# Lending a second tall step to GpSimd in a pairwise-interaction kernel on eight cores

## The chip, the cores and the metric

The kernel runs on all 8 cores of one Trainium2 chip. Each core computes 256 of the 2048 rows of the batch with the same program. The metric is the time on the device of the slowest core, in microseconds.

## The reference, cut to what matters

Each row of the batch looks up 32 embeddings of 64 numbers, one from each of 32 tables. Every pair (i, j) of the 32 fields has a 64 x 64 matrix of its own; z is the 496 bilinear products, and three dense layers follow.

```python
e = jnp.stack([tbl_0[ids[:, 0]], ..., tbl_31[ids[:, 31]]], axis=1)   # 2048, 32, 64
idx_i, idx_j = np.triu_indices(32, k=1)
left = jnp.einsum('bpd,pde->bpe', e[:, idx_i, :], W)                 # 496 pairs
z = jnp.sum(left * e[:, idx_j, :], axis=-1)
h = jnp.concatenate([z, dense_ctx], axis=1)                          # 2048, 512
h = jnp.maximum(h @ W_top1 + b_top1, 0.0)
h = jnp.maximum(h @ W_top2 + b_top2, 0.0)
y = h @ W_top3
```

## The kernel before, in words

Everything is float32. A core works in three phases.

**Gather.** GpSimd issues 64 indirect DMAs (line 297) that bring the rows of the tables; TensorE transposes them by pairs of fields into the two banks of `side` (line 437), and ScalarE copies the transposes to `x` (line 323). This lasts some 84 us. Meanwhile SP loads the weights.

**Steps.** The 496 pairs are cut into 62 steps, in the order of the list `STEPS`. A step is one set of matmuls that leaves 128 x 1024 "left" products in PSUM, and one multiplication of these with the right factors. There are 30 *flat* steps (batch along the partitions; steps 0, 2, 4, ... 58) and 32 *tall* steps (batch along the free axis; `("tall", n)` is step 2n + 1 for n up to 28). The product of a flat step is summed over 64 numbers by three engines: ScalarE adds up half of the pairs with an accumulator (`add_up`, line 330), GpSimd halves the other half twice (lines 306 and 309), and VectorE ends it with a reduce five steps later (`end_sums`, line 407). The product of a tall step is summed by TensorE with a selector matrix, two tall steps at a time (`sum_tall`, line 489, into bank 1 of `side`), five steps behind the second of them: `sum_tall(0)` is issued behind step 8 and sums tall 0 and tall 1, which are steps 1 and 3.

The multiplication of a step is one instruction of VectorE (line 395 flat, line 401 tall). Tall steps in the list `LENT` go another way: ScalarE copies the left products from PSUM to the SBUF buffer `lent` (`copy_left`, line 338, two buffers), and GpSimd multiplies (line 316). Before the change these are tall 0, 4, 8, 12, 16, 20 and 24, so steps 1, 9, 17, 25, 33, 41 and 49.

The left products stand in three places of PSUM (`left`) in turn. Step 3 (`SPARE_STEP`) is the exception: it stands in the spare place, the two banks of `side` that the transposes have left, and no later step waits for that place, except that `sum_tall(0)` writes there. TensorE begins step k when the product (or the copy) of the step that used its place is done: for step 5 that is the copy of step 1, for step 7 the product of step 4, for step 8 that of step 5.

Each engine has a program of its own and works strictly in the order of the steps. ScalarE issues `copy_left(k + 1)` ahead of `add_up(k)`. GpSimd goes through the steps in order and does the two adds of a flat step or the product of a lent one. VectorE does step k and then `end_sums(k - 5)`. TensorE does step k, and then, where it is due, a transpose of z or a `sum_tall`, which waits with `lent_ready` for as many lent products as there are up to the later of its two steps.

**Top.** When the steps are done, TensorE runs the three dense layers.

Of the kernel before, what the change touches and what calls it, by code (L numbers as in the profile page):

```python
# [70 lines left out]
NTALL, NFLAT = 2 * N_TALL, TB * len(FLAT_CELLS)  # L71
# [13 lines left out]
AT = {s: k for k, s in enumerate(STEPS)}  # L85
# [27 lines left out]

CAREFUL = 2

LENT = [AT["tall", n] for n in range(0, NTALL - 4, 4)]
H1_SLOT = (NSTEP - 5) % NLEFT


def lent_before(k):  # L120
    return sum(j < k for j in LENT)

# [16 lines left out]

assert LENT[-1] < NSTEP - 6  # L140

# [18 lines left out]
def build():  # L160
# [14 lines left out]
    with ExitStack() as ctx:  # L175
# [109 lines left out]
        def _(pool):  # L285
# [15 lines left out]
            for k in range(NSTEP):  # L301
                if STEPS[k][0] == "flat":
# [7 lines left out]
                                            ALU.add).then_inc(quartered, 1)  # L310
                elif k in LENT:
                    n = STEPS[k][1]
# [7 lines left out]
        def _(act):  # L320
# [12 lines left out]
            def copy_left(k):  # L333
                n = lent_before(k)
                act.wait_ge(left_done, k + 1)
                if n >= NLENTS:
                    act.wait_ge(lent_ready, n - NLENTS + 1)
                nc.scalar.activation(lent[:, n % NLENTS, :].rearrange("p (h c) -> p h c", h=2), left_at(k),  # L338
                                     ACT.Copy).then_inc(lent_copied, 1)

            for k in range(NSTEP):
                if k + 1 in LENT:
                    copy_left(k + 1)
# [24 lines left out]
        def _(dve):  # L368
# [28 lines left out]
            def multiply_tall(k):  # L397
                _, n = STEPS[k]
                if n >= NTALLS:
                    dve.wait_ge(tall_summed, (n - NTALLS) // TURN + 1)  # L400
                nc.vector.tensor_tensor(tall_products(n), left_at(k), tall_right(n), ALU.mult).then_inc(prod_ready, 1)  # L401
# [7 lines left out]
            for k in range(NSTEP):  # L409
                if k not in LENT:  # L410
                    dve.wait_ge(left_done, k + 1)  # L411
                if STEPS[k][0] == "flat":
                    multiply_flat(k)
                elif k not in LENT:
                    multiply_tall(k)
# [193 lines left out]
```

## Time and profile before

| what | us |
|---|---|
| median of 3 runs | 187.18 (187.06 to 187.4) |
| the profiled execution, time | 187.15 |
| the profiled execution, span of the slowest core (core 3) | 185.6 |
| VectorE busy on core 3 | 70.9 |
| ScalarE busy on core 3 | 78.4 |
| GpSimd busy on core 3 | 112.9, of which 60.6 are the 64 gathers |
| TensorE busy with matmuls on core 3 | 106.1 |

How to read it: the rows below give times in us from the start of a core's span. PE is TensorE, DVE VectorE, ACT ScalarE, POOL GpSimd. A row of the timeline has the start, the duration, the engine, the line of the kernel, the operation, the tiles (written <- read), their shapes, how many instructions are merged, and in brackets the idle time of the engine before it with what ended it. "Remote" there is a releaser that the trace doesn't show. Busy time of TensorE is modelled from its pipelined matmuls, and spans on GpSimd are rough.

### The profile page before, as it was taken

The page shows a single profiled execution, that of the slowest core. Times are in us where ns is not written, and L with a number is a line of the kernel's source. Part 1 is how long each engine was busy: PE and PEld are TensorE (multiplying, and loading weights), DVE is VectorE, ACT ScalarE, POOL GpSimd, SP SyncE. Part 2 cuts the span into 40 slices and gives each one's busy share as a digit, 9 for nine tenths or more (in the row PEclk, how much of TensorE's full clock was granted, in tenths as well). Part 3 has the DMA queues.
Part 4 walks back from the last instruction along what each step waited for, and adds up shares of the span by engine and source line. Part 5 has one row for each costly group of instructions (what it writes and reads, how often), then busy time and mean ns, then how long its engine had stood idle before and what let it go on. Part 6 is the DMA issues. An engine that isn't in the chain of part 4 may idle for free.

```text
span 185.6 us, 3051 instructions; the slowest of 8 cores (180.1 to 185.6 us)
## 1 busy us (share of the span) xinstructions
PE 106.1 (57%) x856; PEld 66.8 (36%) x856; DVE 70.9 (38%) x88; ACT 78.4 (42%) x528; POOL 112.9 (61%) x140
## 2 busy tenths in 40 slices
PE   0001111031111111114646999999999999999995
PEld 0000000010000000001524555555676778887682
DVE  0000000000000000000209898999999798978011
ACT  0022111021111111010009998989898989854111
POOL 4777777777877777840207695959595958622000
PEclk9999999999999999999999999999999999999999
DMA  4999999931111111110000000000000000000000
GB/s 35 265 303 319 332 317 312 321 113 28 28 28 26 23 28 30 28 21 0 0 0 4 0 2 5 0 0 2 4 0 4 2 7 0 5 0 0 4 0 0
DMA packets 5506, 12.04 MB, mean 65 GB/s; under 512 B 2161, under 2 KB 2162, under 8 KB 5362
## 3 DMA queue, kind: packets, MB, share of 16 engines
q1 hardware_dynamic: 3442, 9.76, 16.8%
q0 software_dynamic: 2048, 2.10, 5.8%
q8 instruction: 7, 0.11, 0.2%
q14 instruction: 9, 0.07, 0.1%
HBM read 11.85 MB, written 0.00 MB: 64 GB/s over the span
## 4 chain that ended last, share of the span: by engine, by line
another core or an unknown queue 51%; PE 44%; DVE 2%; issue 1%; ACT 0%; DVEq 0%; ACTq 0%
PE left L475 15%; PE left L462 12%; PE side L489 9%; PE left L508 4%; PE left L455 2%; PE left L553 2%; DVE flat L395 1%; DVE tall L401 1%; PE left L557 0%; PE side L503 0%; ACT h2T L363 0%; PE left L559 0%; ACT y_sb L365 0%; DVEq L411 0%
## 5 line engine op out<-in xcount | busy, mean ns | idle before, releaser
L395 DVE TENSOR_TENSOR flat<-left,rows 128x1024 f32<-128x1024 f32 x30 | 36.5, 1217 | 100.3 <-remote 95.9
L297 POOL DMA_INDIRECT rows<-tbl,ids_sb x64 | 60.6, 946 | 18.6 <-issue 17.0
L330 ACT ACTIVATE flat<-flat 128x64 f32<-128x64 f32 x240 | 57.5, 245 | 5.1 <-DVE flat L395 5.1
L437 PE MATMUL side<-ident,rows 128*128 128x128 f32 x32 | 14.3, 447 | 69.2 <-DMA rows<-tbl,ids_sb 48.5
L330 ACT ACTIVATION_READ_ACCUMULATOR flat<-flat 128x1 f32 x240 | 45.7, 191 | 0.0
L475 PE MATMUL left<-x,w 64*128 64x256 f32 x248 | 34.5, 399 | 7.1 <-DVE flat L395 4.0
L306 POOL TENSOR_TENSOR flat<-flat 128x256 f32<-128x256 f32 x30 | 21.9, 730 | 23.8 <-DVE flat L395 23.7
L323 ACT ACTIVATE x<-side 128x128 f32<-128x128 f32 x32 | 8.9, 277 | 60.8 <-PE side L437 39.5
L437 PEld LDWEIGHTS side<-ident,rows 128*128 128x128 f32 x32 | 5.8, 182 | 77.4 <-issue 77.4
L462 PE MATMUL left<-w,x 64*128 64x512 f32 (+2 forms) x192 | 31.4, 438 | 0.8 <-ACT x L323 0.7
L475 PEld LDWEIGHTS left<-x,w 64*128 64x128 f32 x248 | 23.2, 191 | 20.3 <-issue 18.7
L401 DVE TENSOR_TENSOR tall<-left,x 128x1024 f32<-128x1024 f32 x24 | 29.2, 1218 | 1.2 <-PE left L475 0.7
L316 POOL TENSOR_TENSOR tall<-lent,x 128x1024 f32<-128x1024 f32 x7 | 16.6, 2374 | 7.3 <-ACT lent L338 7.3
L462 PEld LDWEIGHTS left<-w,x 64*128 64x128 f32 x192 | 16.8, 192 | 4.3 <-issue 3.0
L489 PE MATMUL side<-tall,picks 128*32 128x256 f32 x256 | 16.9, 385 | 0.0
L309 POOL TENSOR_TENSOR flat<-flat 128x128 f32<-128x128 f32 x30 | 13.7, 457 | 4.6 <-POOL flat L306 0.5
L338 ACT ACTIVATE lent<-left 128x1024 f32<-128x1024 f32 x7 | 7.2, 1023 | 14.2 <-remote 13.2
L489 PEld LDWEIGHTS side<-tall,picks 128*32 128x32 f32 x256 | 6.8, 109 | 9.6 <-issue 6.4
L407 DVE TENSOR_REDUCE z<-flat 128x8 f32<-128x128 f32 x30 | 8.2, 276 | 0.0
L508 PE MATMUL left<-zT,w_sb 128*128 128x256 f32 x32 | 7.4, 386 | 0.0
L323 ACT ACT_TABLE_LOAD x1 | 1.3, 1283 | 13.0 <-issue 13.0
L508 PEld LDWEIGHTS left<-zT,w_sb 128*128 128x128 f32 x32 | 5.9, 190 | 1.5 <-issue 0.7
(31 smaller groups left out, 26.2 us busy)
## 6 DMA issues: line engine op xcount, KB each, us to landing
w<-w_cross SPq DMA_DIRECT2D x15, 512.0 KB, 6.8
rows<-tbl,ids_sb POOLq DMA_INDIRECT x64
w_sb<-w SPq DMA_DIRECT2D x1, 1024.0 KB
w_sb<-w SPq DMA_DIRECT2D x1, 512.0 KB
w_own_sb<-w_own SPq DMA_DIRECT2D x1, 256.0 KB
ids_sb<-ids SPq DMA_DIRECT2D x1, 32.0 KB, 1.8
z<-dense SPq DMA_DIRECT2D x1, 16.0 KB
w_sb<-w SPq DMA_DIRECT2D x1, 1.0 KB
```

The lines of the kernel that those rows point to most:

```text
L297: pool.indirect_dma_start(rows[:, t, f, :], None, tables[f], bass.IndirectOffsetOnAxis(ap=ids[:, t, f:f + 1], axis=0),).then_inc(rows_load ...
L306: nc.gpsimd.tensor_tensor(pairs[:, :, 0:D // 2], pairs[:, :, 0:D // 2], pairs[:, :, D // 2:D], ALU.add).then_inc(halved, 1)
L309: nc.gpsimd.tensor_tensor(pairs[:, :, 0:D // 4], pairs[:, :, 0:D // 4], pairs[:, :, D // 4:D // 2], ALU.add).then_inc(quartered, 1)
L316: nc.gpsimd.tensor_tensor(tall_products(n), lent[:, lent_before(k) % NLENTS, :].rearrange("p (h c) -> p h c", h=2), tall_right(n), ALU.mul ...
L330: last = nc.scalar.activation(pair, pair, ACT.Copy, accum_out=z[:, t, c, at + r:at + r + 1])
L395: nc.vector.tensor_tensor(out, factors, right, ALU.mult).then_inc(prod_ready, 1)
L401: nc.vector.tensor_tensor(tall_products(n), left_at(k), tall_right(n), ALU.mult).then_inc(prod_ready, 1)
L437: nc.tensor.transpose(x_ps[:, i % K1, :], pair, ident[:, :]).then_inc(x_in_psum, 1)
L462: last = nc.tensor.matmul(at[:, h, col:col + 2 * n * D], x[halves(h), m, t, :], w[halves(h), c, col:col + 2 * n * D], start=True, stop=True)
L475: last = nc.tensor.matmul(left_at(k)[:, h, u * ROWS:(u + 1) * ROWS], w[halves(h), i, col:col + P], x[halves(h), m, :, :].rearrange("p t n ...
L489: last = nc.tensor.matmul(sum_ps[32 * g:32 * (g + 1), :, :].rearrange("p t n -> p (t n)"), picks[:, 30 - 2 * s:62 - 2 * s], tall[:, i % NT ...
L508: got = nc.tensor.matmul(h1_ps[:, q, :], w1[:, c, q * P:(q + 1) * P], zT[:, c, :, :].rearrange("p t n -> p (t n)"), start=first and q % 2 ...
```

## The change

One line, the list of the steps that are lent. Tall 1, which is step 3 and has its left products in the spare place, is lent too, so the list is steps 1, 3, 9, 17, 25, 33, 41 and 49. Every engine's program asks the same list: VectorE leaves out one product (and the wait before it), ScalarE gets a copy ahead of `add_up(2)`, from the two banks of `side`, GpSimd gets a product between the adds of step 2 and those of step 4, and `sum_tall(0)` waits for two lent products and one product of VectorE fewer. The second buffer of `lent` is free for it.

```diff
-LENT = [AT["tall", n] for n in range(0, NTALL - 4, 4)]
+LENT = [AT["tall", n] for n in (0, 1, *range(4, NTALL - 4, 4))]
```

## Rows read from the trace of the kernel before

**Rows 1.** Cores: span and mean granted TensorE clock of each core.

```profile
core 0: 182.9 us, clock 1.000
core 1: 185.3 us, clock 0.999
...
core 3: 185.6 us, clock 0.999
...
core 5: 180.1 us, clock 1.000
```

**Rows 2.** Stretches, core 3: length, PE, PEld, DVE, ACT, POOL busy, clock, DMA, GB/s.

```profile
97.00:103.10 6.10, 4.22 (x28) 2.32 (x29) 5.96 (x7) 6.03 (x44) 4.58 (x5) 1.00 0.01 3
103.10:181.70 78.60, 78.60 (x769) 54.41 (x768) 63.27 (x80) 61.35 (x451) 45.60 (x61) 1.00 0.01 2
```

**Rows 3.** Timeline of TensorE, core 3: steps 1, 5, 6, 7, 8, sum.

```profile
89.76 2.08 PE L475 MATMUL left<-x,w 64*128 64x256 f32 x8 [3.43 <-DVE flat L395]
...
98.24 1.14 PE L475 MATMUL left<-x,w 64*128 64x256 f32 x8 [3.16 <-ACT lent L338]
99.18 1.05 PE L462 MATMUL left<-w,x 64*128 64x512 f32 x4
100.77 1.13 PE L475 MATMUL left<-x,w 64*128 64x256 f32 x8 [0.54 <-DVE flat L395]
102.01 1.13 PE L462 MATMUL left<-w,x 64*128 64x512 f32 x4
103.07 1.07 PE L489 MATMUL side<-tall,picks 128*32 128x256 f32 x16
```

**Rows 4.** Timeline of VectorE, core 3: products of steps 0, 2, 3, 4, 10.

```profile
88.29 1.23 DVE L395 TENSOR_TENSOR flat<-left,rows 128x1024 f32<-128x1024 f32 x1 [88.29 <-remote]
97.14 1.23 DVE L395 TENSOR_TENSOR flat<-left,rows 128x1024 f32<-128x1024 f32 x1 [7.63 <-remote]
98.28 1.21 DVE L401 TENSOR_TENSOR tall<-side,x 128x1024 f32<-128x1024 f32 x1
99.41 1.22 DVE L395 TENSOR_TENSOR flat<-left,rows 128x1024 f32<-128x1024 f32 x1
...
106.32 1.22 DVE L395 TENSOR_TENSOR flat<-left,rows 128x1024 f32<-128x1024 f32 x1 [0.59 <-PE left L462]
```

**Rows 5.** Timeline of ScalarE, core 3: copy of step 1, starts of `add_up(0)`, `add_up(2)`.

```profile
97.07 1.02 ACT L338 ACTIVATE lent<-left 128x1024 f32<-128x1024 f32 x1 [13.17 <-remote]
97.99 0.25 ACT L330 ACTIVATE flat<-flat 128x64 f32<-128x64 f32 x1
...
99.90 0.25 ACT L330 ACTIVATE flat<-flat 128x64 f32<-128x64 f32 x1
```

**Rows 6.** Timeline of GpSimd, core 3: product of step 1, adds of 2, 4.

```profile
98.24 2.36 POOL L316 TENSOR_TENSOR tall<-lent,x 128x1024 f32<-128x1024 f32 x1 [7.25 <-ACT lent L338]
100.56 0.72 POOL L306 TENSOR_TENSOR flat<-flat 128x256 f32<-128x256 f32 x1
...
101.84 0.73 POOL L306 TENSOR_TENSOR flat<-flat 128x256 f32<-128x256 f32 x1
```

**Rows 7.** Timeline of core 5: step 1 and 2, first sum.

```profile
91.19 2.36 POOL L316 TENSOR_TENSOR tall<-lent,x 128x1024 f32<-128x1024 f32 x1 [2.12 <-ACT lent L338]
91.74 1.23 DVE L395 TENSOR_TENSOR flat<-left,rows 128x1024 f32<-128x1024 f32 x1 [4.14 <-PE left L462]
...
93.50 0.74 POOL L306 TENSOR_TENSOR flat<-flat 128x256 f32<-128x256 f32 x1
...
97.79 1.07 PE L489 MATMUL side<-tall,picks 128*32 128x256 f32 x16
```

**Rows 8.** Timeline of core 0: adds of step 4, first sum.

```profile
98.90 0.72 POOL L306 TENSOR_TENSOR flat<-flat 128x256 f32<-128x256 f32 x1
...
100.58 1.07 PE L489 MATMUL side<-tall,picks 128*32 128x256 f32 x16
```

**Rows 9.** Groups by line, core 3: count | busy us, mean ns | idle before.

```profile
L316 POOL TENSOR_TENSOR tall<-lent,x 128x1024 f32<-128x1024 f32 x7 | 16.6, 2374 | 7.3 <-ACT lent L338 7.3
```

## The prediction

> **What bounds the kernel now.** I read four views, in this order. First the spans of the cores, because the metric is the slowest core: cores 3 and 1 need 185.6 and 185.3 us, core 0 182.9 and core 5 180.1 [rows 1]. The profiled execution took 187.15 us, so 1.55 us lie around the span of core 3; the median of the runs is 187.18, and I make the sum against 187.15. What happens on core 5 counts only if core 3 and core 1 lose more than 2 us against it.
>
> Second, the busy time of the engines in two stretches of core 3 [rows 2]. From 103.10 us on TensorE is busy 78.60 of 78.60 us up to 181.70, while VectorE has 15 us to spare and GpSimd 33. So from there TensorE alone sets the pace, and whatever VectorE saves there buys nothing. From 97.00 to 103.10 it is the other way round: VectorE is busy 5.96 of 6.10 us and TensorE 4.22. If the change is to gain, it must gain in these 6 us, by letting TensorE into its long stretch earlier.
>
> Third, these 6 us in order of time. TensorE computes steps 5, 6, 7 and 8 at 98.24, 99.18, 100.77 and 102.01 and then the first selector sum at 103.07 [rows 3]. It waits for the copy of step 1 (3.16 us) and for VectorE's products of steps 4 and 5, which it needs for places of steps 7 and 8. VectorE runs without a pause: step 2 at 97.14, step 3 (the one that the change takes away) at 98.28, step 4 at 99.41, step 5 after another 1.13 us, at 100.54 [rows 4]. ScalarE copies step 1 at 97.07, then adds up step 0 from 97.99 and step 2 from 99.90 [rows 5]. GpSimd multiplies step 1 at 98.24, then does the two adds of step 2 from 100.56 and those of step 4 from 101.84 [rows 6].
>
> The fourth view is the same stretch of cores 5 and 0, for comparison [rows 7, 8].
>
> **The change, part by part.** *VectorE loses the product of step 3.* Steps on VectorE follow each other at 1.13 us (98.28 to 99.41) [rows 4], so step 4 starts at 98.28 in place of 99.41. Step 5 needs the left product that TensorE begins at 98.24 and that takes 1.14 [rows 3], so it starts at about 99.45 in place of 100.54, and its end moves from 101.75 to about 100.7. TensorE can then begin step 7 right behind step 6, at about 100.1, and step 8 at about 101.0, and stands before the first sum at about 101.9 in place of 103.07. Taken alone this is a gain of 1.1 to 1.2 us, passed on in full because TensorE never idles afterwards [rows 2].
>
> *ScalarE gains a copy.* It is issued ahead of `add_up(2)`, so it starts at 99.90, where that begins now [rows 5], and takes the 1.02 us of the one before it [rows 5]: the copy is there at 100.92. The adding up behind it is late by about 0.9 us. It hides: VectorE needs that of step 2 only for step 10, four buffers on, at 106.32 [rows 4], and TensorE needs none of it until a batch of flat sums is transposed.
>
> *GpSimd gains a product.* Its queue is in the order of the steps: product of step 1, adds of step 2, product of step 3, adds of step 4. The product of step 1 ends at 98.24 + 2.36 = 100.60, the adds of step 2 fill 100.56 to 101.84 [rows 6]. The new product starts there (its copy has been ready for 0.9 us) and takes the 2.36 us of the one before it; the mean of seven is 2374 ns [rows 6, 9]. It ends at 101.84 + 2.36 = 104.20. Queued behind it are the adds of step 4, which move from 101.84 to 104.16 and end at about 105.5; VectorE's `end_sums(4)` then comes at about 105.6. That too hides, since the next thing on VectorE is step 10, at 106.32, which waits for TensorE already [rows 4].
>
> *TensorE gains a wait.* `sum_tall(0)` sums tall steps 0 and 1 together, that is steps 1 and 3, and now waits for two lent products in place of one. This is the term that decides. Queued behind the waiting instruction on TensorE are steps 9 to 61 and everything to the end, and every other engine waits for those. No row shows TensorE released by GpSimd, so I bound it: after ScalarE's copy it starts 0.15 us later (98.09 to 98.24), after VectorE's product 0.14 (100.63 to 100.77), and at the coldest start 0.24 (89.52 to 89.76, from VectorE's step 0) [rows 3, 4, 5]. Spans of GpSimd are rough; its queue moves on 0.04 before an instruction's end (100.56 against 100.60) [rows 6]. So the release lies between 0.10 and 0.26 us after 104.16 or 104.20; I take 0.14, the value of the two rows in the same stretch. The sum starts at 104.34, in place of 103.07.
>
> *The sum.* 104.34 - 103.07 = +1.27 us on core 3, with ends of +1.19 (104.26) and +1.39 (104.46). VectorE's saving of 1.1 us disappears entirely: TensorE merely stands idle for 2.4 us (101.9 to 104.34) before a sum that it used to start at once. Behind it TensorE has no idle time to make it up in [rows 2], so the end moves by the same amount: 187.15 + 1.27 = 188.42 us, from 188.34 to 188.54. Nothing new comes behind it: the lent step 9 then reaches GpSimd about as much later as TensorE itself is.
>
> The other cores do not overtake. On core 0 the adds of step 4 begin at 98.90 now, so the new product ends at 101.26 and the sum starts at about 101.4 against 100.58 [rows 8]: +0.8, to 183.7 us. On core 5 GpSimd starts step 1 at 91.19, 0.55 us before VectorE's step 2 at 91.74, where core 3 starts it 1.10 after (98.24 against 97.14) [rows 4, 6, 7]. There VectorE's step 2 and the adds of it are through by about 94.8, and the product ends at about 97.1, 0.65 us before the sum of now at 97.79 [rows 7]: the wait is covered, and the core gains some tenths. It is not the core that counts.
>
> A rule speaks for the change. The Trainium skill's page "Perfetto Trace Analysis", section "Optimization Strategies", says: "When the matmul engine is idle waiting for other engines to finish their work, optimize those engines that are blocking the critical path to keep the matmul engine going." By that rule the unloading of VectorE would give about 186.0 us; the sum above gives 188.4, because the work goes to a queue that ends later still.
>
> **The rivals.** *Faster, 186.0 us: VectorE's saving arrives.* TensorE enters its long stretch 1.1 to 1.2 us earlier. For it speaks that VectorE is the last to release TensorE at steps 7 and 8 [rows 3]. Against it: GpSimd would have to end the new product by about 101.8, so begin it 2.4 us earlier than its queue allows on core 3. The point from which it decides is when the copy of step 1 comes: on cores 1 and 3 it and VectorE's step 2 start together (97.07 and 97.14) after a long wait that the trace doesn't explain, on core 5 the product is even ahead. If that late start of cores 1 and 3 went away, core 0 would be the slowest at 183.7 + 1.55 = 185.3 us. Against that stands the steadiness of the runs (187.06 to 187.4), which a late start that comes and goes would not leave. Chance 0.12.
>
> *No change, 187.2 us: the delay is absorbed.* TensorE's busy time is modelled, and it could hold waits that the page doesn't show, which a later start would eat up. Against it stand 78.60 of 78.60 us and the sums' own waits, of which none shows idle time [rows 2]. The same time would come if step 3 stayed on VectorE in effect, but every engine's program asks the same list. Chance 0.08.
>
> *Slower still, 190.1 us: TensorE slows down after the new idle time.* The granted clock is 1.00 in both stretches (the 2.4 GHz level) [rows 2], but eight matmuls at 89.76, behind 3.43 us of idleness, took 2.08 us against 1.13 later [rows 3]. A stretch like that (89.76 to 93.18 for three steps' worth that later takes about half) would cost 1.7 us more: 188.4 + 1.7 = 190.1. Against it: after 3.16 us of idleness at 98.24 the same eight took 1.14 [rows 3], and the new idle time is 2.4. The Trainium skill's "TensorE: Matmul & The Clock Gate", section "HAM oscillation — how this bites in real kernels", says that waits between groups of matmuls can bring the array back to its lower clock; by it the time would be 190.1, and the row at 98.24 does not bear it out for a gap of this size. Chance 0.06.
>
> **How the numbers follow.** The forecast, the new wait on GpSimd at the first sum, has 0.74 and gives 188.4 us (188.3 to 188.6). About 0.2%, 0.4 us, is what a measurement of this kernel can tell from no change. Forecast and slow clock are slower: 0.80. Absorbed is the same: 0.08. Arriving is faster: 0.12. The range takes in the forecast with its bounds and the absorbed delay, and leaves out the faster case and the slow clock, together 0.18: 186.9 to 189.0.
>
> **What would show it.** Right: a TensorE row of the first sum on core 3 with about 2.4 us of idle time before it, released by GpSimd's `tall<-lent`, starting about 1.3 us later against VectorE's step 2 than now (7.20 in place of 5.93 us); steps 7 and 8 about 0.7 and 1.0 us earlier; eight lent products; core 5 a little shorter, core 0 a little longer. Wrong: the sum at 101.9 with no wait; GpSimd's product clearly shorter or longer than 2.36; cores 1 and 3 starting differently; matmul groups of about 2 us after the wait; or TensorE gaps after the sum that shrink.

## The result, and the profile after

The kernel with the change takes 189.99 us (median of 6, 188.28 to 190.25) against 187.29 us before; the ratio, estimated from all executions, is 1.0115, with a 95% interval of 1.0075 to 1.0155 (that of the two medians is 1.0144). It is slower, as forecast, but by more: +2.7 us between the medians, or +2.2 by the ratio, where +1.27 was forecast. The measured median lies outside the range of 186.9 to 189.0. It is close to the time of the third rival, the lower clock, at 190.1 us. A few executions of the runs below were in a slower state of the chip (190.7 to 204 us); ratios, counts and spans leave these out.

The cores of the profiled execution (190.25 us), span and mean granted clock:

```profile
core 0: 183.3 us, clock 1.000
core 1: 187.9 us, clock 0.991
...
core 3: 188.7 us, clock 0.991
...
core 5: 180.6 us, clock 1.000
```

Cores 1 and 3 are the late ones again and lose 2.6 and 3.1 us against [rows 1]; their clock is 0.991 in place of 0.999. Core 0 loses 0.4.

The timeline of TensorE on core 3, steps 5 to 8, the first sum, and steps 9 to 11 behind it (compare [rows 3]):

```profile
98.60 1.14 PE L475 MATMUL left<-x,w 64*128 64x256 f32 x8 [2.29 <-ACT lent L338]
99.54 1.05 PE L462 MATMUL left<-w,x 64*128 64x512 f32 x4
100.40 1.06 PE L475 MATMUL left<-x,w 64*128 64x256 f32 x8
101.32 1.13 PE L462 MATMUL left<-w,x 64*128 64x512 f32 x4
104.71 1.94 PE L489 MATMUL side<-tall,picks 128*32 128x256 f32 x16 [2.26 <-POOL tall L316]
106.58 1.86 PE L475 MATMUL left<-x,w 64*128 64x256 f32 x8
108.27 1.02 PE L462 MATMUL left<-w,x 64*128 64x512 f32 x4
109.13 1.03 PE L475 MATMUL left<-x,w 64*128 64x256 f32 x8
```

Steps 7 and 8 come early, as they should, and then TensorE stands idle for 2.26 us until GpSimd's product is there. Events of the two profiles are best compared by their distance from the start of step 5, since the late start differs a little: the sum stands 6.11 us behind it (104.71 - 98.60), before 4.83 (103.07 - 98.24). That is +1.28. Then something comes that the forecast left to a rival: the sum takes 1.94 us in place of 1.07 and step 9 takes 1.86 in place of 1.13.

GpSimd and ScalarE on core 3 (compare [rows 5, 6]), the products of steps 1 and 3 with the adds of step 2 between them, and the two copies:

```profile
98.60 2.37 POOL L316 TENSOR_TENSOR tall<-lent,x 128x1024 f32<-128x1024 f32 x1 [6.55 <-ACT lent L338]
100.92 0.74 POOL L306 TENSOR_TENSOR flat<-flat 128x256 f32<-128x256 f32 x1
101.80 0.46 POOL L309 TENSOR_TENSOR flat<-flat 128x128 f32<-128x128 f32 x1
102.21 2.35 POOL L316 TENSOR_TENSOR tall<-lent,x 128x1024 f32<-128x1024 f32 x1
```

```profile
97.43 1.02 ACT L338 ACTIVATE lent<-left 128x1024 f32<-128x1024 f32 x1 [13.18 <-PE left L462]
100.27 1.01 ACT L338 ACTIVATE lent<-side 128x1024 f32<-128x1024 f32 x1
```

The queue is the forecast one: the new product waits for the adds of step 2, takes 2.35 us and releases the sum 0.15 us after its end (104.56 to 104.71).

Stretches of core 3: length, then PE, PEld, DVE, ACT, POOL busy, granted clock, DMA share, GB/s:

```profile
102.00:104.00 2.00, 0.45 (x3) 0.00 (x0) 2.00 (x4) 2.00 (x18) 2.00 (x2) 1.00 0.00 0
104.00:106.00 2.00, 1.29 (x14) 0.68 (x16) 0.89 (x2) 2.00 (x19) 1.86 (x4) 0.67 0.00 0
106.00:108.00 2.00, 2.00 (x14) 1.19 (x8) 0.24 (x1) 1.01 (x9) 1.71 (x4) 0.50 0.00 0
108.00:110.00 2.00, 2.00 (x18) 1.37 (x16) 0.45 (x1) 1.40 (x6) 0.64 (x2) 0.98 0.00 0
```

The granted clock falls from 1.00 to 0.50, the lower of the two levels (1.2 GHz), behind the idle time, and is back by 110. From the sum to step 10 TensorE takes 3.56 us (104.71 to 108.27), before 1.97 (103.07 to 105.04). That is 1.6 us more; on core 1 of the same profile, which also waits 2.26 us and falls, it is 1.4. The two terms give 1.28 + 1.6 = 2.9 us for core 3; measured from step 5 to the end of the span it is 2.7 (188.7 - 98.60 = 90.1 against 185.6 - 98.24 = 87.4).

In four of the six executions at least one late core has a span of 187.9 us or more, and these take 189.95 to 190.25 us; in the other two none has, and they take 188.28 and 188.65, close to the forecast.

### The profile page after: what moved, and what is told of

Its sections match the earlier page's. It is cut to its first block, busy times and chain, and to the rows that moved or that the text cites. A ratio compares the mean times of both kernels' runs of the same rounds, so it can differ in the third digit from the quotient of the medians.

```text
span 188.7 us, 3054 instructions; the slowest of 8 cores (179.6 to 188.7 us)
## 1 busy us (share of the span) xinstructions
PE 107.3 (57%) x856; PEld 67.7 (36%) x856; DVE 70.0 (37%) x87; ACT 79.4 (42%) x529; POOL 115.2 (61%) x141
## 4 chain that ended last, share of the span: by engine, by line
another core or an unknown queue 47%; PE 47%; issue 2%; POOL 2%; ACT 1%; DVE 1%; POOLq 0%; ACTq 0%; DVEq 0%
PE left L475 16%; PE left L462 13%; PE side L489 9%; PE left L508 4%; PE left L455 2%; PE left L553 2%; POOL tall L316 1%; DVE flat L395 1%; ACT lent L338 1%; PE side L475 0%; POOL flat L306 0%; PE left L557 0%; PE side L503 0%; ACT h2T L363 0%
## 5 line engine op out<-in xcount | busy, mean ns | idle before, releaser
L475 PE MATMUL left<-x,w 64*128 64x256 f32 x248 | 35.2, 405 | 6.4 <-DVE flat L395 4.2
L475 PEld LDWEIGHTS left<-x,w 64*128 64x128 f32 x248 | 23.8, 195 | 19.8 <-issue 18.0
L316 POOL TENSOR_TENSOR tall<-lent,x 128x1024 f32<-128x1024 f32 x8 | 19.0, 2373 | 7.9 <-ACT lent L338 7.9
L489 PE MATMUL side<-tall,picks 128*32 128x256 f32 x256 | 17.8, 400 | 2.3 <-POOL tall L316 2.3
```

What stands on the lines that cost most here:

```text
L316: nc.gpsimd.tensor_tensor(tall_products(n), lent[:, lent_before(k) % NLENTS, :].rearrange("p (h c) -> p h c", h=2), tall_right(n), ALU.mul ...
L475: last = nc.tensor.matmul(left_at(k)[:, h, u * ROWS:(u + 1) * ROWS], w[halves(h), i, col:col + P], x[halves(h), m, :, :].rearrange("p t n ...
L489: last = nc.tensor.matmul(sum_ps[32 * g:32 * (g + 1), :, :].rearrange("p t n -> p (t n)"), picks[:, 30 - 2 * s:62 - 2 * s], tall[:, i % NT ...
```

## The experiments

Theory A: the wait on GpSimd at the first sum costs 1.3 us, and its idle time brings the clock down, which costs some 1.6 more. Its rivals stand with the expectations: another cause of the lower clock (B), the copy and the product costing by themselves (C), and later two on ScalarE, its order (D) and its time (E). The first four runs, the second four and the last four were each taken on a chip of their own, beside the kernel before on the same chip.

**Matmuls in the wait.** TensorE is kept busy while it waits. The matmuls write the bank in which step 3's left products stood, so they wait for the copy of step 3.

```diff
+FILL = 2
...
+                if n == 0:
+                    pe.wait_ge(lent_copied, 2)
+                    for _ in range(FILL):
+                        nc.tensor.matmul(side[:, 0, :], ident[:, :], w[:, 0, :], start=True, stop=True)
                 pe.wait_ge(lent_ready, lent_before(last_step + 1))
```

> The changed kernel, with two matmuls that nobody reads (128x128 by 128x512, into the idle bank of side) issued by TensorE between step 8 and the first sum, while it waits for GpSimd's product of step 3. Theory A (the change costs a wait of 1.3 us at the first sum, and the idle time of 2.3 us in that wait brings TensorE's clock down, which costs another 1.7 us): the sum still starts 7.2 us after VectorE's step 2, the granted clock stays 1.000 on cores 1 and 3, no matmul group of 1.9 us follows, 188.4 us. Theory B (the lower clock has another cause than the idle time, the heavier load of the other engines or the later start of these cores): the clock falls as before, 190.0 us. If the wait itself costs nothing and only the clock does: 187.2.

Measured: 189.36 us, ratio 1.0101 (1.0082 to 1.012). TensorE on core 1, step 8, the filling, the sum and step 9:

```profile
101.45 1.13 PE L463 MATMUL left<-w,x 64*128 64x512 f32 x4
102.51 1.98 PE L487 MATMUL side<-w,ident 128*128 128x512 f32 x4
104.85 1.07 PE L494 MATMUL side<-tall,picks 128*32 128x256 f32 x16 [0.36 <-POOL tall L317]
105.85 1.13 PE L476 MATMUL left<-x,w 64*128 64x256 f32 x8
```

The wait is the same, 6.12 us behind step 5 (98.73), and the sum runs at full speed. No late core is above 187.9 us any more (the changed kernel had 188.4 to 188.7). But the median is 1 us above the 188.4 of theory A. In the profile step 5 began 0.7 us later on core 1 than in the kernel before (98.73 against 97.99), and on core 3 the clock fell at step 5 already, so that the filling came late and pushed the sum back to 105.35, 7.25 behind step 5. From step 5 to the end of the span core 1, without a fall, takes 88.5 us against 87.3 in the kernel before (187.2 - 98.73, 185.3 - 97.99): +1.2, the wait alone. So this run speaks for theory A on the clock behind the sum; why the late cores began later, and with them 1 us of the median, stays open. The filling doesn't keep the clock up ahead of it: half of the late-core executions (5 of 10) still have 0.991 or less.

**The wait alone.** The kernel before, where the sum also waits for ScalarE's adding up of step 6.

```diff
                 pe.wait_ge(lent_ready, lent_before(last_step + 1))
+                if n == 0:
+                    pe.wait_ge(summed_by_act, 4)
```

> The kernel before, with one wait added: TensorE begins the first sum only when ScalarE has added up step 6, which on core 3 is at 105.63 instead of 103.07. Nothing is lent that was not lent before. Theory A: the sum starts 2.7 us later and TensorE is idle for 2.6 us; the whole wait is passed on, 187.2 + 2.7 = 189.9 us, and on cores 1 or 3 the clock falls in some executions, with groups of 1.9 us, up to 191.6. Theory B (lending brings the clock down): the clock stays 1.000, 189.9 us. If TensorE makes up for a late sum: clearly under 189.5.

Measured: 192.13 us, ratio 1.0268 (1.0238 to 1.0297), slightly above the upper figure. TensorE on core 3, the sum and steps 9 to 11:

```profile
105.79 1.07 PE L491 MATMUL side<-tall,picks 128*32 128x256 f32 x16 [2.76 <-ACT flat L330]
106.79 1.63 PE L475 MATMUL left<-x,w 64*128 64x256 f32 x8
108.20 1.92 PE L462 MATMUL left<-w,x 64*128 64x512 f32 x4
109.91 1.43 PE L475 MATMUL left<-x,w 64*128 64x256 f32 x8
```

Nothing is lent beyond what the kernel before lends, and the clock falls all the same: theory B is out. All eight cores have this wait, of 2.20 to 2.76 us in the profile, and seven of them fall behind it; core 1 does not, after 2.73 us. Over all executions 28 of the 48 core executions show a clock of 0.991 or less. In the executions of the kernel before beside it, 6 of 136 do, all on the late cores.

**The product first.** GpSimd multiplies step 3 ahead of the adds of step 2.

```diff
-            for k in range(NSTEP):
+            for k in [0, 1, 3, 2, *range(4, NSTEP)]:
                 if STEPS[k][0] == "flat":
```

> The changed kernel, with one order changed: GpSimd multiplies step 3 ahead of the two adds of step 2. All three engines do the same work as in the changed kernel. Theory A: the product starts when its copy is there, at 101.05 on core 3's old clock of events, ends at 103.41, and the sum starts at 103.55, 6.4 us after VectorE's step 2; idle time 1.6 us, so little or no fall of the clock: 187.7 us. Theory C (the extra copy and product cost by themselves, wherever they stand): about 190 as with the change.

Measured: 188.12 us, ratio 1.0044 (1.0029 to 1.006). TensorE on core 1, the sum and steps 9 to 12:

```profile
103.61 1.07 PE L489 MATMUL side<-tall,picks 128*32 128x256 f32 x16 [1.47 <-POOL tall L316]
104.61 1.14 PE L475 MATMUL left<-x,w 64*128 64x256 f32 x8
105.58 1.02 PE L462 MATMUL left<-w,x 64*128 64x512 f32 x4
106.47 1.13 PE L475 MATMUL left<-x,w 64*128 64x256 f32 x8
107.75 1.13 PE L462 MATMUL left<-w,x 64*128 64x512 f32 x4
```

The median is 1.9 us below that of the first run with the change, but most of that is the lower clock: no late core is above 186.9 us here. Against the 188.4 us that the changed kernel takes when no fall counts, the other order saves 0.3. Theory C, which expected about 190 in any order, is out. The clock is at 0.991 in 8 of 14 late-core executions here too; in the profile core 3 falls at steps 6 to 8, behind 3.36 us of idleness ahead of step 5, and its sum is no later for it (5.33 us behind step 5, core 1 5.31), because it waits for GpSimd anyway. The sum stands 5.31 behind step 5, +0.48, just as expected; the missing 0.4 us is at step 12, which begins 1.28 behind step 11 in place of some 0.9. What it waits for there is the next experiment's question.

**The sum later.** The first sum moves behind step 10, so that nothing waits for the product.

```diff
-                if given + TURN <= NTALL and AT["tall", given + TURN - 1] <= k - SUM_LAG:
+                if given + TURN <= NTALL and AT["tall", given + TURN - 1] <= k - SUM_LAG and (k >= 10 or given):
```

> The changed kernel, with the first sum issued behind step 10 in place of step 8, so that TensorE need not wait for GpSimd's product. If the wait at the sum is all that the change costs, VectorE's saving now arrives: 186.0 to 186.3 us. Theory A with the queues followed on: no wait of TensorE before the sum and a clock of 1.000, but ScalarE, which is busy without a pause from 97.07 to 105.6, copies step 9 only at 106.6 to 107.6 (1.0 us later than before), and TensorE waits for that copy at step 12 (107.75 against 106.75): 188.2 us. Theory C: about 190.

Measured: 188.27 us, ratio 1.005 (1.0023 to 1.0078). TensorE on core 3, steps 9 to 12:

```profile
102.20 1.13 PE L475 MATMUL left<-x,w 64*128 64x256 f32 x8 [0.20 <-DVE flat L395]
103.23 1.13 PE L462 MATMUL left<-w,x 64*128 64x512 f32 x4
104.29 1.07 PE L489 MATMUL side<-tall,picks 128*32 128x256 f32 x16
105.29 1.13 PE L475 MATMUL left<-x,w 64*128 64x256 f32 x8
107.61 1.13 PE L462 MATMUL left<-w,x 64*128 64x512 f32 x4 [1.19 <-ACT lent L338]
```

Without the wait the change still costs 0.9 us. ScalarE's second copy makes it reach the copy of step 9 only at 106.46, and TensorE's lead is gone at step 12. In the changed kernel this second wait lay hidden behind the first.

**The copy earlier too.** As above, and ScalarE copies step 9 ahead of adding up step 6. Its control is the same pair of moves without the lending, and a third run has the product first in place of the later sum. A fourth has the earlier copy alone.

```diff
+                if k == 6:
+                    copy_left(9)
-                if k + 1 in LENT:
+                if k + 1 in LENT and k != 8:
                     copy_left(k + 1)
```

> The changed kernel with the first sum behind step 10, and besides ScalarE copies step 9 ahead of adding up step 6 in place of ahead of step 8. Theory A with the queues followed on (the wait at the sum went, and ScalarE's copy of step 9 was what came next): neither wait is left, step 12 begins right behind step 11, and VectorE's saving arrives as far as TensorE can use it: 0.7 to 0.9 us under the kernel before, 186.4 to 186.6 us. If ScalarE's copy is not the second limit: 188.2 as without the move.

> The kernel before (step 3 on VectorE) with the same two moves: first sum behind step 10, copy of step 9 ahead of adding up step 6. Theory A: what a gain of the kernel with both moves and step 3 lent comes from is the lending, so without it the moves give nothing: VectorE holds TensorE up to step 10, 187.3 to 187.6 us. If the moves alone bring the gain: 186.5.

> The changed kernel with GpSimd multiplying step 3 ahead of the adds of step 2 and ScalarE copying step 9 ahead of adding up step 6. The wait at the first sum stays at +0.5 us, the second wait (for the copy of step 9, 0.4 us) goes: 187.7 us. If the extra copy and product cost by themselves: still 188.1.

> The changed kernel with only ScalarE's copy of step 9 moved ahead of adding up step 6. Theory A: the wait at the first sum is untouched (7.2 us after VectorE's step 2, +1.3 us, with idle time of 2.3 us), and the copy of step 9 was hidden behind it: as with the change, 188.3 to 190.2, with a fall of the clock behind the sum on core 1 or 3 in about half of the executions. If ScalarE is what the change costs: 187.2 or less.

Measured: 187.49 us with both moves, ratio 1.0005 (0.9987 to 1.0023); 188.02 without the lending, 1.0027 (1.0011 to 1.0043); 188.3 with the product first, 1.0056 (1.0035 to 1.0078); 189.73 with the copy alone, 1.0134 (1.0088 to 1.018). So all that the first one wins is to be no slower than before. Where its lead goes is seen in the distances of sums from step 5, in us, on one late core each without a fall of the clock (starts of the rows of line 489 or 491):

| kernel | 1st sum | 2nd | 3rd | 4th | 14th |
|---|---|---|---|---|---|
| before | 4.83 | 9.60 | 14.39 | 19.04 | 68.85 |
| changed (the later run) | 6.11 | 10.76 | 15.54 | 20.19 | 70.01 |
| product first, copy earlier | 5.32 | 10.10 | 14.89 | 20.29 | 70.11 |
| copy earlier alone | 6.11 | 10.76 | 15.55 | 21.09 | 70.91 |
| sum later | 6.13 | 10.51 | 15.31 | 19.95 | 69.77 |
| sum later, copy earlier | 6.13 | 9.05 | 13.84 | 19.05 | 68.87 |
| sum later, copy earlier, not lent | 7.18 | 10.10 | 14.90 | 19.54 | 69.36 |

So the copy and the product of step 3 need not cost anything by themselves, which speaks against theory C once more. The copy alone has a fall that counts in three of its six executions, as theory A expected. With both moves TensorE is 0.55 us ahead at the second and third sums, and level again at the fourth. Its row at step 20, core 3, and the stretches of the same core:

```profile
116.05 1.13 PE L464 MATMUL left<-w,x 64*128 64x512 f32 x4 [0.29 <-ACT lent L338]
```

```profile
97.00:104.00 7.00, 5.74 (x36) 3.49 (x36) 7.00 (x8) 7.00 (x47) 5.79 (x5) 1.00 0.01 2
104.00:116.00 12.00, 11.76 (x106) 6.38 (x104) 10.27 (x14) 12.00 (x89) 10.40 (x16) 1.00 0.01 3
```

TensorE now waits for the copy of step 17. ScalarE (the fourth busy time) is busy for all 19 us from 97 to 116, so it can't pay back the 1.0 us of the extra copy; copying step 9 earlier only hands the debt to the next copy. That is also why the runs with the product first and with the copy alone lose between their third and fourth sums (step 20 waits 0.48 and 0.63 us for ScalarE's copy on core 1), and why the former came out above the expected 187.7. The control missed too, by 0.4 us: its second sum stands at 10.10 in place of 9.60, so without the lending the two moves cost 0.5 us. That the first sum had filled a wait of TensorE for VectorE, which holds up steps 7 to 10 there, is my reading; no run without the lending takes the two moves apart. Lending step 3 wins just that back.

**More copies early, and less adding up.** The first moves the copies of steps 9, 17 and 25. The second has the sum later and takes 0.96 us of adding up from ScalarE, as much as the copy costs it, by leaving four of the eight pairs of step 0 out (their sums are set to zero); the third is its control without the change.

```diff
-                for r in range(ACT_PAIRS):
+                for r in range(4 if k == 0 else 0, ACT_PAIRS):
...
+            nc.vector.memset(z[:, 0, 0, 0:4], 0.0)
```

> The changed kernel with the first sum behind step 10 and the copies of steps 9, 17 and 25 each ahead of one more adding up. Theory D (ScalarE's order: its copies come late behind the adding up): the wait for the copy of step 17 at step 20 goes too and the lead that TensorE has at step 13 (0.55 us) lasts: 186.7 to 186.9 us. Theory E (ScalarE's time: from 97 to 116 it has no idle time in which to do one more copy, so its debt of 1.0 us only moves, to VectorE's flat buffers): 187.2 to 187.6.

> The changed kernel with the first sum behind step 10; ScalarE adds up only four of its eight pairs of step 0 (the other four sums are set to zero by VectorE at the start), which saves it the 0.96 us that the copy of step 3 costs it. The result lacks these four sums. Theory A with ScalarE as what comes next: its copy of step 9 comes as early as before the change, the wait at step 12 shrinks from 1.2 to 0.2-0.5 us and VectorE's saving arrives in part: 186.8 to 187.3 us. If ScalarE is not what costs once the sum no longer waits: 188.2.

> The kernel before with the same four pairs of step 0 left out of ScalarE's adding up (and set to zero): the control. ScalarE does not hold up the kernel before: 187.2 to 187.4 us. If a lighter ScalarE alone brings the gain: 186.8 or less.

Measured: 188.27 us, ratio 1.0034 (1.0014 to 1.0054); 187.49, 1.0008 (0.9992 to 1.0023); 187.32, 0.9998 (0.9985 to 1.0011). Early copies don't help: in the first, TensorE meets its wait for ScalarE further on (0.54 us, at 136.49 on core 5), as theory E has it, but the clock had fallen at steps 5 to 7 on both late cores of that profile. The executions give the size: of the six in which no late core has a clock of 0.991 or less, five take 187.25 to 187.68 us, as theory E expected (187.2 to 187.6), and none comes near the 186.7 to 186.9 of theory D. In the second the 0.9 us of the sum moved later is gone, but nothing is gained, which I had not expected. ScalarE and TensorE there (core 5, step 5 at 98.13), the copy of step 9 and step 12, and then the same two events before (core 3, step 5 at 98.24):

```profile
105.47 1.02 ACT L338 ACTIVATE lent<-left 128x1024 f32<-128x1024 f32 x1
...
106.63 1.13 PE L463 MATMUL left<-w,x 64*128 64x512 f32 x4 [0.24 <-ACT lent L338]
```

```profile
105.63 1.01 ACT L338 ACTIVATE lent<-left 128x1024 f32<-128x1024 f32 x1
...
106.78 1.13 PE L462 MATMUL left<-w,x 64*128 64x512 f32 x4
```

Step 12 begins 8.50 us behind step 5, before 8.54. In the kernel before, the copy of step 9 ended at 106.64 and TensorE arrived just then, so no idle time showed. With VectorE relieved TensorE arrives earlier and waits for the same copy.

**The changed kernel once more.**

> The changed kernel once more, beside the others. Theory A: cores 1 and 3 without a fall of the clock near 186.9 us and with one behind the first sum near 188.5; a fall on one of the two in more than half of the executions; 188.3 to 190.3 us.

Measured: 188.4 us, ratio 1.0067 (1.0043 to 1.0092). The median is that of the forecast; only one execution has a fall that counts, where the first run had four. Here cores 5 and 7 were the late ones, in the changed kernel and in the one before it. Of the six executions one has a late core of 188.2 us (189.81 us in all); the others lie at 188.2 to 188.45. TensorE on core 5, whose clock is 0.991, from step 5 to the sum:

```profile
98.14 1.70 PE L475 MATMUL left<-x,w 64*128 64x256 f32 x8 [2.07 <-ACT lent L338]
99.56 1.98 PE L462 MATMUL left<-w,x 64*128 64x512 f32 x4
101.27 1.42 PE L475 MATMUL left<-x,w 64*128 64x256 f32 x8
102.49 1.05 PE L462 MATMUL left<-w,x 64*128 64x512 f32 x4
104.25 1.07 PE L489 MATMUL side<-tall,picks 128*32 128x256 f32 x16 [0.70 <-POOL tall L316]
```

The clock fell here too, but behind the idle time ahead of step 5. Steps 5 to 7 are slow, the idle time before the sum shrinks from 2.26 to 0.70 us, and the sum stands 6.11 behind step 5 all the same. A fall there costs nothing here, because TensorE would have waited anyway: both late cores have a span of 186.6 us, and core 7 has no fall.

## Why the prediction was wrong

**What bounds the kernel: right up to 103, half right behind.** TensorE is busy from there on, but it does not set the pace alone, as the next two points show. The late cores set the time, and a wait there is passed on: +1.28 at the first sum is +1.16 at the fourteenth (70.01 against 68.85).

**VectorE's saving: right in place, wrong in worth.** Steps 7 and 8 came early: 1.80 and 2.72 us behind step 5, before 2.53 and 3.77. But "taken alone this is a gain of 1.1 to 1.2 us, passed on in full because TensorE never idles afterwards" was wrong. TensorE showed no idle time because the copy of step 9 came just in time; no idle time didn't mean that nothing else held it. With the wait on GpSimd gone and ScalarE as light as before, the gain is nil (ratio 1.0008).

**ScalarE's copy: "it hides" held only because the sum's wait hid it.** With the sum moved out of the way the change costs 0.9 us (188.27 us), and taking as much work off ScalarE takes that away again (187.49 us). The forecast followed the adding up behind the copy, but not ScalarE's next copy, that of step 9.

**GpSimd's product and TensorE's wait: right.** 2.35 us for 2.36, a release of 0.15 us for 0.14, the sum 7.21 us behind VectorE's step 2 (104.71 - 97.50) for 7.20, idle for 2.26 us for 2.4. Where the clock doesn't fall behind the sum this is the whole change: 188.28 and 188.65 in the first six executions, and five of the six later ones, against a forecast of 188.4.

**The lower clock: priced rightly, its chance far too small.** This is the step that failed. The forecast let the first sum and what follows it run at the full clock behind the new idle time. The lower clock was left to a rival, with 1.7 us (measured 1.4 and 1.6 in the profile; its stretch from 89.76 to 93.18 held two steps, not three, and two steps later take about half of it, so the price stands) and a chance of 0.06, from one row: "after 3.16 us of idleness at 98.24 the same eight took 1.14 [rows 3], and the new idle time is 2.4". One row was one draw. Of the late-core executions of the kernel before beside the experiments, 27 of 134 show a clock of 0.991 or less. Where they fell isn't recorded, but the kept profile of the control with less adding up falls behind this same wait ahead of step 5 (3.32 us, core 7, then 2.08 us for the eight matmuls of step 7). With the change it is 18 of 36 (both runs, and the copy earlier alone), about 10 of them, judged by spans of 187.9 us or more, behind the sum, where nothing hides it. And I counted one core where the metric takes the slower of two late ones: 8 of 18 executions had a fall that counted, 4 of the 6 in the result. So the times lie in two groups, near 188.4 and near 190, and the range should have reached to the second. Which of them the median of six falls into looks like luck: 189.99 in the first run, 188.4 in the later one. The two runs have different late cores, and a difference between chips isn't ruled out. What decides between a fall and none in one execution stays open.

The Trainium skill's "TensorE: Matmul & The Clock Gate", section "HAM oscillation — how this bites in real kernels", tells of waits between groups of matmuls that bring the array back to its lower clock, and was set aside because of that row. The runs agree that waits can do so, and by shorter ones than the DMA waits of its example: here the clock fell to 0.50 behind 2.26 us. The sentence of the Trainium skill's "Perfetto Trace Analysis", section "Optimization Strategies", did not carry here (188.4 us without a fall, where it would have given 186.0): VectorE, which released TensorE last, was relieved, and two other engines stood right behind it.

**The rivals.** The faster case did not come: no arrangement that was run with step 3 lent beats the kernel before. Absorbing did not take place, but for 0.1 us. Cores 5 and 0 came out as forecast when they are measured from step 5 to the end of the span: core 5 gained 0.2 us (180.6 - 94.27 against 180.1 - 93.57) and core 0 lost 0.7 (183.3 - 95.76 against 182.9 - 96.09), where some tenths and 0.8 were expected; their whole spans, +0.5 and +0.4, also hold another start of step 5. Open are why two cores start late, and which two; the late pair was 1 and 3, and in the last four runs, on another chip, 5 and 7.

## What to carry to other kernels

When work moves from one engine to another, look at all that the receiving queue does before it, and then ask which copy or product arrives "just in time" next: a chain without idle time can be held by several engines at once, and relieving one of them gains nothing. A new idle time on TensorE has two prices, its length and the clock behind it; if one row shows no fall, that is a single draw, and with several cores that matter the chance must be taken over all of them. Moving the producer ahead in its queue, or the consumer back, brought the median to 188.1 and 188.3 us here, with one execution of 19 near 190; against the executions of the change without a fall that counts (188.4) it won only 0.1 to 0.3 us.

## What the runs showed of the hardware

Idle times of 2.26 us (the changed kernel, cores 1 and 3) and 2.76 (the wait alone, core 3) were followed by a fall of the granted clock to 0.50, while 3.16 us (before, core 3), 2.26 (the changed kernel once more, core 7) and 2.73 (the wait alone, core 1) were not: with the same program and the same idle time it differs by execution and by core. A fall shows as groups of up to 2.1 us in place of 1.0 to 1.1. Behind the first sum, where nothing hides it, it cost 1.4 to 1.7 us: from the first sum to the second it is 6.07 and 6.23 us (the changed kernel, cores 1 and 3) and 6.33 (the wait alone, core 3), where it is 4.65 without a fall (the changed kernel once more, core 7).
